# A fused four-layer residual kernel: preparation and steps in another order, more warm-up matmuls, and one half of a rearrangement issued from another queue

**Profiler page.** One profiled execution on the slowest core, in us unless ns is written; L12 is line 12 of the kernel. 1 busy time (PEld: TensorE's weight loads), 2 busy tenths in 40 slices (PEclk: granted clock), 3 DMA queues, 4 the chain that ended last, 5 costly groups with the idle time before them and its releaser, 6 DMA issues.

```text
span 265.1 us, 4892 instructions; the slowest of 8 cores (257.0 to 265.1 us)
## 1 busy us (share of the span) xinstructions
PE 226.0 (85%) x1593; PEld 153.7 (58%) x1593; DVE 193.2 (73%) x887; ACT 118.9 (45%) x259; POOL 54.3 (20%) x86
## 2 busy tenths in 40 slices
PE   0879599989889798799999999978779897798981
PEld 0837123546855445587999988745556464664451
DVE  1999899954889958765294388845984797498274
ACT  0332327462625346663133222773378028248951
POOL 8910220001111000100100310000730316046513
PEclk9999867999999759999999999997999999599998
DMA  3999820000362000000000600073006006000002
GB/s 83 284 306 328 176 91 2 2 2 0 125 233 94 26 5 0 4 1 2 0 0 4 237 2 1 1 251 148 5 1 236 3 1 238 5 1 4 1 2 79
DMA packets 10543, 19.81 MB, mean 75 GB/s; under 512 B 1872, under 2 KB 4116, under 8 KB 10006
## 3 DMA queue, kind: packets, MB, share of 16 engines
q1 hardware_dynamic: 9222, 14.65, 16.7%
q10 hardware_dynamic: 1296, 4.85, 5.7%
HBM read 9.43 MB, written 0.52 MB: 38 GB/s over the span
## 4 chain that ended last, share of the span: by engine, by line
PE 54%; DVE 25%; ACT 6%; SPq 4%; DMA 4%; issue 4%; POOL 2%; DVEq 0%; POOLq 0%; ACTq 0%
PE bank L1540 9%; PE bank L1498 7%; DVE rowmax L708 6%; PE bank L1552 6%; PE bank L1357 5%; PE bank L1463 4%; PE bank L1481 4%; PE bank L1523 4%; SPq L834 3%; PE bank L1247 3%; DMA ks<-parts 3%; PE bank L1364 2%; DVE raw L538 2%; DVE raw L546 2%; DVE raw L544 2%
## 5 line engine op out<-in xcount | busy, mean ns | idle before, releaser
L1177 ACT ACTIVATE work<-bank 128x512 f32<-128x512 f32 x84 | 45.5, 606 | 20.2 <-PE bank L1481 19.8
L708 DVE TENSOR_REDUCE rowmax<-bank 128x2 fp32r<-128x512 f32 x64 | 40.5, 680 | 10.8 <-PE bank L1463 10.5
L1463 PE MATMUL bank<-ks,qs 63*128 63x256 f32 x192 | 23.7, 339 | 8.1 <-DMA ks<-parts 3.9
L1498 PE MATMUL bank<-work,vp 128*32 128x256 f32 x384 | 27.9, 415 | 0.4 <-DVE raw L721 0.3
L1463 PEld LDWEIGHTS bank<-ks,qs 63*128 63x128 f32 x192 | 16.2, 207 | 16.1 <-issue 6.2
L1481 PE MATMUL bank<-qs,ks 64*128 64x256 f32 x192 | 24.1, 336 | 1.1 <-DMA qs<-nm 0.5
L1481 PEld LDWEIGHTS bank<-qs,ks 64*128 64x128 f32 x192 | 15.6, 199 | 13.5 <-issue 7.8
L705 DVE CUSTOM_DVE_ANT_0 c1t<-bank,big_q 128x256 bf16<-128x256 f32 x64 | 23.2, 421 | 0.0
L721 DVE STREAM_TRANSPOSE raw<-bank 128x512 f32<-128x512 f32 x12 | 8.6, 714 | 16.3 <-PE bank L1498 16.3
L933 POOL TENSOR_TENSOR work<-work,big_k 128x512 f32<-128x512 f32 x12 | 13.7, 1160 | 21.9 <-ACT work L1175 21.9
L1498 PEld LDWEIGHTS bank<-work,vp 128*32 128x32 f32 x384 | 10.8, 115 | 9.6 <-issue 2.6
(11 more groups left out here) (254 smaller groups left out, 494.4 us busy)
## 6 DMA issues: line engine op xcount, KB each, us to landing
qs<-parts SPq DMA_DIRECT2D x18, 256.0 KB, 2.5
ks<-parts SPq DMA_DIRECT2D x18, 256.0 KB, 2.9
parts<-in_w_gate ACTq DMA_DIRECT2D x1, 1024.0 KB, 12.8
parts<-in_w_hid ACTq DMA_DIRECT2D x1, 1024.0 KB, 15.9
w_down<-in_w_down ACTq DMA_DIRECT2D x1, 1024.0 KB, 16.5
staged_in<-in_w_in SPq DMA_DIRECT2D x1, 1024.0 KB, 12.2
staged_in<-in_w_in ACTq DMA_DIRECT2D x1, 768.0 KB, 8.0
staged_in<-in_w_in SPq DMA_DIRECT2D x1, 768.0 KB, 5.1
```

Of the source, the lines that this page charges most:

```text
L708: a = dve.tensor_reduce(tops.rearrange("p (t a) -> p t a", a=1), bank[:, :].rearrange("p (t s) -> p t s", t=TC), AX, ALU.max)
L1177: act.activation(tile, scores, ACT.Exp, scale=HD ** -0.5).then_inc(L.probs.of(b), 1)
L1463: m = pe.matmul(bank[h][:, t * S:(t + 1) * S], of.qs[at, column, t * P:(t + 1) * P], of.ks[at, column, :], start=True, stop=True)
L1498: m = pe.matmul(pv_bank[HW * i:HW * (i + 1), (k % 2) * S:(k % 2 + 1) * S], of.vp[:, c, DC * (j % HALF) + j // HALF, :], probs_tile(n, b, j ...
```

**Timings so far.**

| what | value |
|---|---|
| time, median of 3 runs (lowest to highest) | 266.15 us (264.23 to 267.77) |
| the profiled execution's own time | 267.25 us |
| span of the slowest core (7) in it | 265.1 us |
| spans of all 8 cores | 257.0 to 265.1 us |
| PE busy, share of the span | 226.0 us, 85% |
| DVE busy | 193.2 us, 73% |
| ACT busy | 118.9 us, 45% |
| POOL busy | 54.3 us, 20% |
| share of the chain that ended last: PE, DVE, ACT, SP queue, DMA | 54%, 25%, 6%, 4%, 4% |

**Task.**

```python
# layer 0
chol = cholesky(raw.T @ raw + 1e-4 * eye, lower=True)
mtr = sign_fix(raw @ solve_triangular(chol, eye, lower=True).T)
x0 = (((x @ basis.T) * spectral) @ mtr * rank) @ output_basis
# layer 1: modulated RMS norm, attention, SwiGLU with 1024 hidden columns
x = x + attention(tc_rmsnorm(x, t, g1, b1), Wq, Wk, Wv, Wo)
x = x + (silu(y @ gate_w.T) * (y @ hid_w.T)) @ out_w.T     # y = tc_rmsnorm(x, t, g2, b2)
# layer 2
attn = softmax(q @ k.T / 4)
coh = sigmoid(tanh([x, c] @ Wc1.T + bc1) @ Wc2.T + bc2)
mod = attn * coh; mod = mod / (mod.sum(-1) + 1e-8)
out = (0.79 * mod + 0.21 * field_softmax) @ v @ Wout.T + bout
# layer 3: masked attention, RMS norm, scale and shift by silu(c) @ Wc.T + bc
attn = softmax(where(mask, -inf, q @ k.T / 4))
out = rms(attn @ v @ Wo.T) * rms_scale * (1 + scale) + shift
```

**Patch.** Every list of `ORDER` is rearranged, except that GpSimd's changes by the place of two entries. On ScalarE, the three stackings of layer 1's k for batch 0 (`1.0:stack:1`) are issued in its own queue, where SyncE issued all six before. Warm-ups rise from 80 in `FILL` to 101, and from 2 to 12 in `ortho`. In the preparation, TensorE's copy of `x` into the two accumulators moves behind four pieces of the weight split, and ScalarE makes the mask tables ahead of the split of `w_hid` instead of behind it. The diff, with most of the `ORDER` lists left out:

```diff
--- before.py
+++ after.py
...
-        1.0:ortho 1.0:xT 1.1:xT 1.0:rawq:0 1.0:top 1.0:rawk:0 1.0:q 1.0:k 1.1:rawq:0 1.0:shares 1.1:q 1.0:smax:0-3 1.1:rawk:0
...
+        1.0:ortho 1.0:top 1.0:xT 1.1:xT 1.0:rawq:0 1.0:rawk:0 1.0:q 1.0:k 1.1:rawq:0 1.0:shares 1.1:q 1.0:smax:0-4 1.1:rawk:0
...
     "scalar": """
-        1.0:squares 1.0:inv:0 1.1:squares 1.0:q 1.0:top 1.0:k 1.1:inv:0 1.1:keep 1.0:v 1.1:q 1.1:k 1.1:v 2.0:split 1.0:probs:0-1
...
+        1.0:squares 1.0:top 1.0:inv:0 1.1:squares 1.0:q 1.0:keep 1.0:k 1.0:stack:1 1.1:inv:0 1.1:q 1.0:v 1.1:k 2.0:split 1.1:v 1.0:probs:0-15
...
     "sync": """
-        1.0:stack:0-1 1.1:stack:0-1 1.0:max:0-1 1.1:max:0-1 2.0:stack:0-1 2.0:max:0-1 2.1:stack:0-1 3.0:load 2.1:max:0-1 3.0:stack:0-1
-        3.0:max:0 3.1:stack:0-1 3.0:max:1 3.1:max:0-1 3.0:resid 3.1:resid""",
+        1.0:stack:0 1.1:stack:0-1 1.0:max:0-1 1.1:max:0-1 2.0:stack:0-1 2.0:max:0 3.0:load 2.0:max:1 2.1:stack:0-1 2.1:max:0-1
+        3.0:stack:0-1 3.0:max:0 3.1:stack:0-1 3.0:max:1 3.1:max:0-1 3.0:resid 3.1:resid""",
 }
 
 
 
 FILL = {
-    (1, 'probs', 4, 0): 2, (1, 'pv', 1, 1): 26, (1, 'smax', 0, 0): 12, (1, 'smax', 12, 0): 13, (1, 'smax', 14, 0): 2,
-    (2, 'pv', 1, 1): 12, (2, 'pv', 3, 1): 6, (3, 'smax', 2, 0): 6, (3, 'smax', 6, 0): 1,
+    (1, 'probs', 0, 0): 3, (1, 'probs', 4, 0): 3, (1, 'probs', 6, 0): 2, (1, 'pv', 1, 1): 26, (1, 'smax', 0, 0): 10,
+    (1, 'smax', 8, 0): 1, (1, 'smax', 10, 0): 3, (1, 'smax', 12, 0): 1, (1, 'smax', 14, 0): 1, (1, 'yT', 0, 0): 1,
+    (2, 'probs', 4, 0): 2, (2, 'probs', 8, 1): 1, (2, 'pv', 1, 1): 12, (2, 'pv', 3, 1): 6, (2, 'smax', 8, 1): 2,
+    (2, 'wo', 0, 0): 2, (3, 'probs', 6, 0): 1, (3, 'probs', 8, 0): 1, (3, 'probs', 10, 0): 1, (3, 'pv', 2, 1): 5,
+    (3, 'q', 0, 0): 1, (3, 'smax', 2, 0): 9, (3, 'smax', 2, 1): 2, (3, 'smax', 14, 1): 2, (3, 'wo', 0, 1): 1,
+    (3, 'xT', 0, 1): 2,
 }
 
 ONCE = ("ortho", "top", "shares")
@@ -1065,20 +1068,22 @@
                 act.activation(ranked_c[:, b, :], w_outb[:, 1, :], ACT.Copy, scale=rank[:, 1, b:b + 1]).then_inc(s_copied, 1)
             act.wait_ge(s_rstd, 1)
             act.activation(fld[0:NBATCH, 1, :], fld[0:NBATCH, 0, :], ACT.Copy, scale=fs[:, 3:4]).then_inc(s_fld_n, 1)
-            rest_out(3, 7)
+            rest_out(3, 4)
+            act.copy(ident_bf[:], ident[:]).then_inc(s_tables, 1)
+            act.wait_ge(s_mask_in, 16 * len(mask_loads))
+            act.activation(big_q[:], mask_q[:], ACT.Copy, scale=BIG).then_inc(s_tables, 1)
+            rest_out(4, 5)
+            act.activation(big_k[:], mask_k[:], ACT.Copy, scale=BIG).then_inc(s_tables, 1)
+
+            for t in range(TC):
+                rest_out(5 + t, 6 + t)
+                act.activation(keys_left[:, t, :], mask_q[:, t, :], ACT.Identity, scale=-1.0, bias=ones[:, 0:1],
+                               accum_out=some_key[:, t:t + 1]).then_inc(s_keys, 1)
             split_hi(act, *SPLITS[2])
             act.wait_ge(s_fld_t, 1)
             for c in range(DC):
                 act.activation(fld_t[:, c, :], banks[4][:, c * NBATCH:(c + 1) * NBATCH], ACT.Identity,
                                scale=ln_cols[:, c, 0:1], bias=ln_cols[:, c, 1:2]).then_inc(s_fld, 1)
-            act.copy(ident_bf[:], ident[:]).then_inc(s_tables, 1)
-            act.wait_ge(s_mask_in, 16 * len(mask_loads))
-            act.activation(big_q[:], mask_q[:], ACT.Copy, scale=BIG).then_inc(s_tables, 1)
-            act.activation(big_k[:], mask_k[:], ACT.Copy, scale=BIG).then_inc(s_tables, 1)
-
-            for t in range(TC):
-                act.activation(keys_left[:, t, :], mask_q[:, t, :], ACT.Identity, scale=-1.0, bias=ones[:, 0:1],
-                               accum_out=some_key[:, t:t + 1]).then_inc(s_keys, 1)
             rest_out(7, len(rests))
 
             def high_parts(b, what, columns, whole_ok, hi_ok):
@@ -1136,6 +1141,19 @@
                         elif n == 3:
                             a = act.copy(of.qk_hi[:, DC * side:DC * (side + 1), :], bank[:, :].rearrange("p (c s) -> p c s", c=DC))
                         a.then_inc(L.qk_hi.of(b), 1)
+                    if what == "stack":
+
+                        dst, part = (of.qs, of.ks)[k], slice(DC * k, DC * (k + 1))
+
+                        def stack(src, slot):
+                            act.dma_start(dst[slot:P:SLOTS_OF_DIM, :, :].bitcast(F32),
+                                          src[:, part, :].bitcast(F32)).then_inc(L.stacked.of(b), 16)
+
+                        act.wait_ge(*L.qk_hi.at(b, k + 1))
+                        stack(of.qk_hi, 0)
+                        stack(of.qk_hi, (2, 1)[k])
+                        act.wait_ge(*L.qk_lo.at(b, k + 1))
+                        stack(of.qk_lo, (1, 2)[k])
                     if what == "v":
 
                         bank = head.wait_filled(act, n, b, "v")
@@ -1288,10 +1306,6 @@
             for b in range(NBATCH):
                 pe.wait_ge(*h_spec_ok.at(b, 1))
             pe.matmul(banks[2][0:HC, :], raw[:, 0:HC], h_spec, start=True, stop=True).then_inc(s_product, 1)
-            pe.wait_ge(s_vch, mark["cross"])
-            for b in range(NBATCH):
-                pe.wait_ge(*x_loaded.at(b, 16))
-                pe.matmul(acc_of[b][:, :], ident[:], own[b].x_in[:, :, :].rearrange("p t d -> p (t d)"), start=True, stop=True)
             pe.wait_ge(s_copied, COPIED["y1"])
             pe.matmul(banks[1][0:HC, :], ea_t[:], y1, start=True, stop=True).then_inc(s_product, 1)
             pe.matmul(banks[2][0:HC, :], raw[:, HC:C], h_spec, start=True, stop=False)
@@ -1299,6 +1313,10 @@
             pe.matmul(banks[2][0:HC, :], zs_less[:], h1, start=False, stop=True).then_inc(s_product, 1)
             pe.wait_ge(s_vch, mark["from_z"])
             rest(3, 7)
+            pe.wait_ge(s_vch, mark["cross"])
+            for b in range(NBATCH):
+                pe.wait_ge(*x_loaded.at(b, 16))
+                pe.matmul(acc_of[b][:, :], ident[:], own[b].x_in[:, :, :].rearrange("p t d -> p (t d)"), start=True, stop=True)
 
             def low_rank(b, h, ranked, last):
 
@@ -1333,7 +1351,7 @@
             def once(what):
                 if what == "ortho":
                     pe.wait_ge(s_copied, COPIED["t2"])
-                    busy(2, banks[5])
+                    busy(12, banks[5])
                     pe.wait_ge(s_vch, mark["ec_t"])
                     pe.matmul(banks[4][0:HC, :], ec_t[:], t2.rearrange("p b s -> p (b s)"), start=True, stop=True).then_inc(s_product, 1)
                     for c in range(DC):
```

More of the change, by code:

```diff
@@ L46 @@
     "tensor": """
[L47 to L62, removed]
-    "vector": """
-        1.0:ortho 1.0:xT 1.1:xT 1.0:rawq:0 1.0:top 1.0:rawk:0 1.0:q 1.0:k 1.1:rawq:0 1.0:shares 1.1:q 1.0:smax:0-3 1.1:rawk:0
[L65 to L75, removed]
@@ L76 @@
-    "scalar": """
-        1.0:squares 1.0:inv:0 1.1:squares 1.0:q 1.0:top 1.0:k 1.1:inv:0 1.1:keep 1.0:v 1.1:q 1.1:k 1.1:v 2.0:split 1.0:probs:0-1
[L78 to L85, removed]
+        1.0:ortho 1.0:xT 1.1:xT 1.0:inv:0 1.0:q 1.0:k 1.1:q 1.1:inv:0 1.0:v 1.0:smax:0-5 1.1:k 1.0:smax:6-11 1.1:v 1.0:smax:12-13
@@ new lines @@
+        1.0:probs:0-1 1.1:smax:0-1 1.0:smax:14-15 1.0:probs:2-5 1.1:smax:2-3 1.0:probs:6-7 1.1:smax:4-7 1.0:pv:0 1.0:probs:8-9
+        1.0:pv:1 1.0:probs:10-13 1.1:smax:8-9 1.0:probs:14-15 1.1:smax:10-11 1.0:pv:2-3 1.1:probs:0-1 1.1:smax:12-13 1.1:probs:2-3
+        1.1:smax:14-15 1.0:wo 1.1:probs:4-7 1.1:pv:0 1.0:yT 1.1:pv:1 1.1:probs:8-9 1.0:ffn:0 1.1:probs:10-11 1.0:ffn:1 1.1:probs:12-13
+        1.0:ffn:2 1.1:pv:2 1.0:down:0 1.1:probs:14-15 1.0:ffn:3-4 1.1:pv:3 1.0:ffn:5 1.0:down:1 1.1:wo 1.0:ffn:6-7 1.0:down:2-4 1.1:yT
@@ new lines @@
+        1.0:down:5-6 1.1:ffn:0 1.0:down:7 1.1:ffn:1 2.0:xT 1.1:down:0 1.1:ffn:2 2.0:q 2.0:v 2.0:k 1.1:ffn:3-4 1.1:down:1 1.1:ffn:5-6
+        2.0:smax:0-3 1.1:down:2-4 2.0:smax:4-7 2.0:coh1 2.0:smax:8-9 1.1:ffn:7 1.1:down:5 2.0:smax:10-11 1.1:down:6 2.0:probs:0-1
+        1.1:down:7 2.0:probs:2-3 2.0:smax:12-15 2.1:xT 2.0:probs:4-5 2.1:q 2.0:probs:6-7 2.1:k 2.0:coh2 2.0:probs:8-9 2.0:pv:0-1
+        2.0:probs:10-11 2.1:coh1 2.0:sumv 2.1:smax:0-1 2.0:probs:12-13 2.1:smax:2-3 2.1:coh2 2.0:probs:14-15 2.1:smax:4-7 2.0:pv:2-3
@@ new lines @@
+        2.1:smax:8-9 2.1:v 2.1:smax:10-13 2.0:wo 2.1:probs:0-1 2.1:smax:14-15 3.0:mod 2.1:probs:2-3 3.0:xT 2.1:probs:4-7 3.0:q 3.0:k
+        2.1:probs:8-11 2.1:pv:0-1 2.1:probs:12-15 2.1:pv:2 2.1:sumv 3.0:smax:0-1 2.1:pv:3 3.0:smax:2-7 2.1:wo 3.0:smax:8-11 3.1:xT
+        3.1:mod 3.1:q 3.1:k 3.0:smax:12-13 3.0:probs:0-1 3.1:v 3.0:probs:2-3 3.0:smax:14-15 3.0:probs:4-7 3.1:smax:0-3 3.0:v
+        3.1:smax:4-5 3.0:probs:8-9 3.1:smax:6-9 3.0:probs:10-11 3.0:pv:0 3.1:smax:10-11 3.0:pv:1 3.0:probs:12-13 3.1:smax:12-13
@@ new lines @@
+        3.1:probs:0-1 3.1:smax:14-15 3.0:probs:14-15 3.1:probs:2-3 3.0:pv:2 3.1:probs:4-5 3.0:pv:3 3.1:probs:6-9 3.1:pv:0
+        3.1:probs:10-11 3.1:pv:1 3.1:probs:12-15 3.1:pv:2-3 3.0:wo 3.1:wo""",
+    "vector": """
```

(25 more changed lines are left out.)

**After the run.** Run time went up by 1.1%.

The changed kernel took 268.58 us (median of 4 runs, 266.94 to 268.72); the kernel before took 266.96 us beside it on the same chip. The ratio is 1.0113, 95% interval 1.0062 to 1.0164: slower by 1.1%, where 262 us had been forecast.

The account below looks back on a forecast made before the run. Bounds: TensorE's chain, then stackings, then TensorE and VectorE alternating, with clock separating cores. Stackings -1.5, preparation with ten warm-ups 0, clock -1 and -2.5, other 21 warm-ups +1: -4.0 us, hence 262.0 us, range 256.5 to 267.5.

Parts of the forecast that it names:

- The second queue: Layer 1's stackings: issuing k's three on a second queue beside q's brings last issue about 1.5 us sooner.
- The ten warm-ups: Ahead of the orthogonalization's last product: ten more warm-ups cost 2.2 us, because VectorE already waits for that product.
- The preparation: Weight split: copy of x moved behind, little gained; earlier tables spare ScalarE's wait at its end; both -2.0 us.
- The clock: Warm-ups over the scores shorten core 7's low clock at 90-100 us, -1 us; layers 2-3 warm-ups speed slowest core, -2.5 us.
- The rival of the prediction: Warm-ups delay TensorE without holding the clock: 2.2 + 4.7 us less 1.5 + 2.0 saved, about 269.5 us; chance unstated.

**Why the prediction was wrong.**

The prediction was 262.0 us, faster by 1.6%; the kernel took 268.58 us, 1.0113 of before. The main cause is the ten added warm-ups ahead of the orthogonalization's last product: with 2 in place of 12 the kernel took 262.39 us, 0.979 of before. The second is ScalarE's issue of k's three stackings: with them back on SyncE it took 265.00 us, 0.991 of before. With both undone it took 259.05 us, 0.9725. The two gains don't add in full (3.2% and 2.0% alone, 3.8% together).

**The second queue, -1.5 us: this step failed.** It held that the six DMAs that place layer 1's q and k by heads (the stackings), issued in one queue, delay the last transfer. From the last product to the first score matmul it took 15.2 us with ScalarE's queue and 15.2 us with SyncE's alone, because the transfers, not the issues, are the limit: the last issue came 0.4 us sooner with two queues, the last landing 15.1 us after the product with either, and the DMA engines were full at 382 GB/s in one kernel and 381 GB/s in the other. The Trainium skill says this in "DMA: Bandwidth & Descriptors", section "Issuing engines are not separate DMA queues": the engines' queues run on the same 16 DMA engines, and a second issuer saves only the issuing time; the trace agrees. The term also rests on a misread row: 72.01 us is the issue of the fifth stacking, which took 1.41 us where the others took 0.6 us; the sixth is issued at 73.47 us and lands 3.50 us later. The first scores did come 1.6 us sooner than before (15.2 against 16.8 us), but with SyncE's queue alone just as much. What the traces show in its place is a 16 KB transfer of instructions: before, it started among the six issues on all cores (11.6 to 13.1 us after the last product, the first issue at 9.2 us), and in the changed kernel ahead of them (7.6 to 8.1 us). That it is the cause is inferred from this.

**What the issues cost ScalarE was left out.** The three took 2.2 us in its in-order queue, and a copy behind them was the input of VectorE's next step. VectorE stood idle for 1.84 us, and the first row maximum came 18.0 us after the last product instead of 16.1 us. With that copy moved ahead of the issues, and nothing else, the kernel took 264.92 us, 0.9885 of before.

**The ten warm-ups, +2.2 us: right at their place, this term failed as a whole.** With 2 in place of 12 the product came 1.8 us sooner, but averaged over cores and runs the span fell by 5.9 us, from 263.2 to 257.3 us. Another 1.4 us is the DMAs that place q and k for layer 3's scores: the time from the last one's issue to the scores was 4.5 us with 12 warm-ups and 3.1 us with 2. The remaining 2.7 us go with the clock: over the runs the mean granted clock rose from 0.951 to 0.961, which over these spans is an estimated 2.9 us of clock less lost.

**The preparation, -2.0 us: the size was wrong.** The last piece of the weight split started at 57.5 us instead of 57.2 us (medians of the cores), so 0.3 us were lost where 2.0 us were to be won. Moving the copy of x cost about 1 us: with it put back the orthogonalization's last product came at 59.8 us instead of 60.9 us. TensorE waits between small products there and was granted 0.50 from 30 to 40 us (0.66 on the slowest core before). What the early tables won wasn't tried. With the copy put back the time was the same, 268.13 us, so the copy's place isn't behind the result.

**The clock, -1 and -2.5 us: the first came, the second didn't.** The mean time at the lower level between 60 and 125 us fell from 7.7 to 5.5 us per core, an estimated 1.1 us at half speed; but before 75 us, in the preparation, it rose from 8.1 to 13.7 us. With both delays undone it is zero on all cores, and the mean clock over the runs 0.967. In the changed kernel TensorE was busy 1.18 us of the 3 us in which VectorE caught up, and the clock fell after that. So the difference between the cores, which was to shrink, didn't bring the slowest core forward; the cores became slower on average instead, 263.2 us over the runs, against 259.3 us of the kernel before in the runs beside the experiments.

**The rival of the prediction**, warm-ups that delay TensorE without holding the clock (269.5 us), comes near the time, but partly by luck: the warm-ups of the three layers are not where the loss lies, as the kernel that keeps them, but has 2 warm-ups ahead of the last product and all six DMAs on SyncE, is 2.75% faster than before. How that gain divides between the new lists, the 21 warm-ups and the early tables wasn't tried.

**What to carry to other kernels.**

Warm-ups ahead of an instruction that another engine already waits for were paid in full here; put them where the profile shows TensorE idle, and count that side first. Before DMA issues are moved to a computing engine, look whether the transfers already fill the DMA engines, and what stands behind the issues in that engine's order: a short copy that another engine needs belongs ahead of them. When a change is slower as a whole, undo its parts one by one: here two small ones, undone, left a gain of 2.75%.

**What was unexpected in the hardware.**

Twenty more instructions on TensorE at 59 us made the scores behind a transfer at 201 us come 1.4 us later (median of the cores), together with a 16 KB instruction transfer that fell into it on all eight. The Trainium skill, "Advanced Engine Details and Errata", section "ISA Cache", gives a cache line as 16 KB, 256 instructions. The trace agrees with that size: every transfer of the queue named instruction (q8) during the run is 16,384 bytes, in one packet of 0.9 to 2.5 us in the eight traces. Six DMAs of 256 KB had landed 15.1 us after the product ahead of them where such a transfer started before the first issue, and after 16.7 us or more where it started among the later ones. So the number of instructions ahead of a tight transfer can decide whether a fetch meets it; that the fetch is what slows it is inferred.
